# Score operands of four float attention layers: from a rearrangement through DRAM to 0/1 products on TensorE, copied out by ScalarE

## The chip, the cores and the metric

One core of a Trainium2 chip runs the whole program. The metric is the device time of one execution in microseconds (us); less is better. The median of three runs of the kernel before is 521.39 us (518.12 to 523.13).

## The reference

Two batches of 512 rows of 128 numbers pass through a chain of six attention layers with two feed-forward blocks between them:

- a1, a2: attention whose q, k, v and probabilities are rounded to 8 bits, 16 heads of 8. a1 attends to the rows themselves, a2 to a context of 77 rows.
- ff0: a gated feed-forward block.
- l1 (77 context rows, 16 heads), sa (the 512 rows themselves, causal, 16 heads), ca (77 context rows, 16 heads), then the feed-forward block ff2, and l3 (77 context rows, 8 heads of 16, causal). These four are the float layers.

For each head of a float layer:

```
q = x @ Wq (+ bq);  k = ctx @ Wk (+ bk);  v = ctx @ Wv (+ bv)
p = softmax(scale * q @ k.T)        # per head, over the keys
x = layernorm(x + concat(p @ v) @ Wo)
```

All of it is float32. The scores q @ k.T are computed from bf16 operands: the kernel splits q and k into three bf16 parts each (high, middle, low: PARTS) and stacks six products of parts along the contraction: six blocks of head-width rows.

## The kernel before, in words

A planner in the same file (class `Plan`) writes the order of every engine's work ahead of time. Each step has a cost, steps it comes after, a landing time and perhaps a place in PSUM to take and give back; a table of numbers (`BONUS`) shifts the urgency of steps. The order on each engine is then fixed, and an engine that waits holds back all that is planned behind it. The two batches, b0 and b1, go through the layers side by side, so that one's serial stretches lie beside the other's work. Where the planner sees a gap on TensorE it puts in matmuls of constants that nobody reads (`fill`, line 959).

PSUM has three pairs of banks (`PAIR0` to `PAIR2`, the last also used as two halves) and two single banks (`MB`, `PV`). Scores, rows, tiles, keys/values and feed-forward chunks take pairs.

The life of one float layer and batch:

1. `turn`, `take`, `project` (976, 1552, 996) give q in PSUM; `kv` (1119 to 1128) gives k and v.
2. The split: `high` on ScalarE (1619, 1621) and `low`, `middle`, `lower` on VectorE (1420, 1432, 1439) write the three bf16 parts into PARTS, 128 partitions of head dimensions.
3. Rearrangement: the score matmuls need, for each head, the six blocks of its 8 (or 16) dimensions on partitions 0 to 95 and the heads side by side in the free dimension. SyncE's `part` (877) writes each part to DRAM, and `stack` (899), after all three, reads DRAM back into QS (inside BIG) and KS in three runs of blocks. In all 48 writes and 48 reads for four layers, two operands and two batches. `stack` also waits until the layer before has used its operands.
4. Groups of four heads: `rows` (1147, mask 1151) computes scores with queries on partitions, `row_max` (1475 to 1482) takes the maxima, `shift` (1495, 1497), `shift_turn` (1163), `shift_take` (1631) and `shift_stack` (906, a DMA) place minus the maxima as two more contraction rows at partitions 96 and 97; `tile` (1179, mask 1182) computes the shifted scores with keys on partitions; `tile_exp` (1659) exponentiates them; `sum` (1198) multiplies by the values; `group`, `return`, `divided` (1665, 1210, 1505 to 1510) bring the result back.
5. `out` (1076), `add`, layer norm (`stats`, `root`, `center`, `final`: 1253 to 1303, root on GpSimd at 1694).

`rows` of a layer wait for all six reads of `stack` at their first matmul:

```
Tensor.first((name, b, "rows"), stacked["k", b].at(name), stacked["q", b].at(name))
```

Of the kernel before, what the change touches and what calls it, by code (L numbers as in the profile page):

```python
# [21 lines left out]
F32 = mybir.dt.float32  # L22
BF16 = mybir.dt.bfloat16
F16 = mybir.dt.float16
ALU = mybir.AluOpType
# [3 lines left out]
P = 128  # L29
# [15 lines left out]
PARTS_ORDER = {"q": (0, 1, 2), "k": (2, 1, 0)}  # L45
RUNS = ((5, 0, 2, 1), (3, 0, 1, 2), (0, 0, 0, 3))
BLOCKS = 6
GROUP = 4
SHIFT_ROW = 96
# [86 lines left out]
for L_ in FLOAT_LAYERS:  # L136
    L_.row_steps = ([(0, 0)] if L_.self_attention else []) + [(c, p) for c in range(L_.self_attention, L_.chunks)
                                                             for p in range(2)]
    L_.tile_steps = [(k, p) for k in range(L_.key_tiles) for p in range(2) if (k, p) != (3, 1)]
# [7 lines left out]
PROJECTS = [(w, "a1", b) for b in range(B) for w in "kqv"] + [(w, "a2", b) for w in "kvq" for b in range(B)]  # L147
UNIT_STEPS = ("scores", "max", "exp", "recip", "factor", "round", "rest", "ptrans", "pttake", "pv")
# [12 lines left out]
    ('', 'sa_o', 0): -7, ('', 'sa_o', 1): 9, ('', 'sa_x', 0): 222, ('', 'sa_x', 1): 96, (0, 'ca', 0): -178,  # L161
# [1642 lines left out]
```

## Time and profile before

| | us |
|---|---|
| median of 3 runs | 521.39 (518.12 to 523.13) |
| the profiled execution's own time | 521.01 |
| its span, first to last instruction | 519.2 |
| TensorE matmuls busy, mean granted clock | 429.3 (83%), 0.938 |
| VectorE busy | 363.7 (70%) |
| ScalarE busy | 300.8 (58%) |
| GpSimd busy | 171.6 (33%) |

The quantised layers take the first 205 us or so, the float layers the rest. The busy share of TensorE holds the matmuls of constants at line 959. A granted clock of 1.00 in a stretch is 2.4 GHz, 0.50 is 1.2 GHz. Where an engine waited for several semaphores the view names one of them; "issue" means that it names none.

### The profile page before, as it was taken

The numbers are of one execution on the slowest core, as the hardware profiler recorded it, in microseconds if no ns is written. First come the engines' busy times: TensorE is split into PE (matmuls) and PEld (weight loads), VectorE is DVE, ScalarE is ACT, GpSimd is POOL, SyncE is SP. The second block draws the span as 40 slices with busy tenths as digits, with TensorE's granted clock in tenths as the row PEclk, the third lists the DMA queues.
The fourth block names the chain that finished last, engine by engine and source line by source line (L and its number), as shares of the span: only waits on it lengthen the run. The fifth ranks groups of instructions, "written<-read, shape, count | busy, mean of one in ns | idle before, by whom it ended". The sixth has DMA issues, their size and how long they took to land.

```text
span 519.2 us, 11568 instructions
## 1 busy us (share of the span) xinstructions
PE 429.3 (83%) x4098; PEld 280.8 (54%) x4098; DVE 363.7 (70%) x868; ACT 300.8 (58%) x810; POOL 171.6 (33%) x335
## 2 busy tenths in 40 slices
PE   5978788878788779998896499999996779998793
PEld 4645455555456565663544255665665535567561
DVE  4899999999988686463565298983145625696374
ACT  2897989888999995228290016258851237500422
POOL 1378888888887886200000000000000000120000
PEclk9999999999999999999799599999999658999867
DMA  7798000000000000214007226000005120004301
GB/s 235 258 360 195 7 16 9 9 1 2 2 3 1 3 3 1 61 32 95 3 11 129 44 62 124 3 3 2 5 13 106 43 53 8 17 10 91 93 3 40
DMA packets 15189, 27.96 MB, mean 54 GB/s; under 512 B 5594, under 2 KB 12778, under 8 KB 13994
## 3 DMA queue, kind: packets, MB, share of 16 engines
q1 hardware_dynamic: 15132, 27.22, 20.6%
q8 instruction: 33, 0.54, 0.5%
q14 instruction: 24, 0.20, 0.1%
HBM read 21.89 MB, written 4.81 MB: 51 GB/s over the span
## 4 chain that ended last, share of the span: by engine, by line
PE 30%; DVE 10%; DMA 8%; issue 8%; POOL 6%; ACT 3%; SPq 1%; POOLq 0%; DVEq 0%; ACTq 0%
PE PVb L1198 6%; POOL SCRATCH L1735 5%; PE PAIR L1147 4%; PE PAIR L1179 4%; DVE NM L1479 4%; DMA k_parts_sa<-PARTS 2%; DMA BIG<-MT 2%; PE MBb L1105 1%; PE PAIR L1092 1%; PE PAIR L1210 1%; DMA BIG<-q_parts_ca 1%; ACT SCRATCH L1659 1%; PE PAIR L959 1%; PE MBb L1210 1%; DMA BIG<-q_parts_sa 1%
## 5 line engine op out<-in xcount | busy, mean ns | idle before, releaser
L1735 POOL TENSOR_SCALAR SCRATCH<-EB,RW 128x512 f16<-128x512 f32 (+1 forms) x224 | 122.9, 549 | 18.8 <-PE PAIR L1043 0.9
L1589 ACT ACTIVATE EB<-PAIR,NM 128x512 f32<-128x512 f32 (+1 forms) x256 | 126.2, 508 | 4.0 <-ACT NM L1577 0.7
L1694 POOL TENSOR_TENSOR RS<-VE,HALF 128x4 f32<-128x4 f32 x16 | 16.6, 1036 | 298.3 <-DVE VE L1263 179.5
L1343 DVE TENSOR_REDUCE MX<-PAIR 128x2 f32<-128x1024 f32 x64 | 77.5, 1212 | 1.5 <-PE PAIR L1022 1.2
L1147 PE MATMUL PAIR<-KS,BIG 96*128 96x77 bf16 (+4 forms) x422 | 48.5, 255 | 29.9 <-DMA KS<-k_parts_sa 11.6
L959 PE MATMUL PAIR<-MASK,IDB 128*128 128x256 bf16 x453 | 60.9, 281 | 4.9 <-DMA MASK<-in_masks_c 4.9
L1043 PE MATMUL PAIR<-IDH,SCRATCH 128*128 128x128 f16 (+1 forms) x640 | 49.3, 220 | 11.1 <-POOL SCRATCH L1735 5.9
L1378 DVE TENSOR_SCALAR SCRATCH<-PAIR 128x1024 bf16<-128x1024 f16 (+1 forms) x80 | 54.3, 680 | 4.5 <-PE PAIR L1043 4.3
L1479 DVE TENSOR_REDUCE NM<-PAIR 128x2 f32<-128x1024 f32 (+2 forms) x43 | 40.3, 981 | 22.1 <-PE PAIR L1151 22.0
L1147 PEld LDWEIGHTS PAIR<-KS,BIG 96*128 96x128 bf16 x422 | 29.3, 114 | 48.4 <-issue 24.8
L1482 DVE TENSOR_REDUCE NM<-PAIR 128x8 f32<-128x616 f32 x40 | 30.4, 794 | 35.6 <-PE PAIR L1147 35.4
L1179 PE MATMUL PAIR<-BIG,KS 98*77 98x512 bf16 (+4 forms) x186 | 49.4, 353 | 5.8 <-DMA BIG<-MT 2.8
L1589 ACT ACTIVATION_READ_ACCUMULATOR EB<-PAIR,NM 128x1 f32 x256 | 52.5, 205 | 0.0
L959 PEld LDWEIGHTS PAIR<-MASK,IDB 128*128 128x128 bf16 x453 | 44.0, 101 | 13.6 <-DMA MASK<-in_masks_c 4.9
L1043 PEld LDWEIGHTS PAIR<-IDH,SCRATCH 128*128 128x128 f16 (+1 forms) x640 | 37.0, 101 | 21.3 <-POOL SCRATCH L1735 19.4
L1659 ACT ACTIVATE EB<-PAIR 77x1024 f32<-77x1024 f32 (+3 forms) x45 | 38.0, 900 | 16.4 <-PE PAIR L1179 9.7
L1022 PE MATMUL PAIR<-BIG,SCRATCH 128*128 128x512 bf16 x128 | 43.2, 382 | 4.2 <-ACT EB L1589 2.3
L1659 ACT ACTIVATE SCRATCH<-PAIR 77x1024 f32<-77x1024 f32 (+3 forms) x44 | 37.6, 907 | 9.4 <-PE PAIR L1182 8.9
L1552 ACT COPY HT<-MBb 128x512 f32<-128x512 f32 x15 | 8.8, 590 | 52.8 <-PE MBb L976 52.8
L1665 ACT COPY OP<-PVb 128x512 f32<-128x512 f32 x28 | 16.3, 584 | 35.6 <-PE PVb L1198 35.6
L1062 PE MATMUL PVb<-SCRATCH 128*128 128x8 bf16 x512 | 22.5, 168 | 13.6 <-DVE SCRATCH L1378 13.6
L1062 PEld LDWEIGHTS PVb<-SCRATCH 128*128 128x128 bf16 x512 | 17.8, 97 | 28.8 <-DVE SCRATCH L1378 28.4
(153 smaller groups left out, 754.7 us busy)
## 6 DMA issues: line engine op xcount, KB each, us to landing
BIG<-in_zeros_c SPq DMA_DIRECT2D x1, 2048.0 KB, 8.4
V<-in_v_c SPq DMA_DIRECT2D x1, 2048.0 KB
BIG<-in_zeros_c SPq DMA_DIRECT2D x1, 1792.0 KB, 8.5
KS<-in_zeros_c SPq DMA_DIRECT2D x1, 1536.0 KB
q_parts_l<-PARTS SPq DMA_DIRECT2D x12, 128.0 KB, 1.7
BIG<-q_parts_l SPq DMA_DIRECT2D x4, 384.0 KB
Rrows<-in_rows SPq DMA_DIRECT2D x1, 1024.0 KB, 11.7
BIG<-q_parts_l SPq DMA_DIRECT2D x4, 256.0 KB
```

The lines of the kernel that those rows point to most:

```text
L959: pe.matmul(bank[:, 0:2 * P], IDB[:, :], MASK[:, :, :], start=True, stop=True)
L1022: ins = pe.matmul(pair_of(("scores", g))[:, i, :], q, KBD[:, b, heads[i], :], start=True, stop=True)
L1043: last = pe.transpose(th[0:L.key_rows, m * P:(m + 1) * P], PQ[:, g % NR, i, j * width:(j + 1) * width], IDH[:, :])
L1062: last = pe.matmul(o, ptv[:, c:c + P], VI[:, b, j, h * DH0:(h + 1) * DH0], start=(j == 0), stop=(j == QT - 1))
L1147: last = pe.matmul(out, QS[0:SHIFT_ROW, b, h, t * P:(t + 1) * P], keys_of(L, b)[0:SHIFT_ROW, h, 0:n], start=True, stop=not masked)
L1179: last = pe.matmul(out, keys_of(L, b)[0:r, h, k * P:k * P + kn], QS[0:r, b, h, lo:SEQ], start=True, stop=not L.causal)
L1343: ins = dve.tensor_reduce(MX[:, g % NR, 0:2], banks[:, :, :], AX_X, ALU.max)
L1378: dve.tensor_scalar(PT[0:kn, g % 2, :], half_of(("ptrans", g))[0:kn].bitcast(F16), ROUND_HALF + 255.0, ROUND_HALF, ALU.min, ALU.subtract). ...
L1479: ins = dve.tensor_reduce(NM[:, b, i % 2, heads, c], src[:, :, 0:(c + 1) * P], AX_X, ALU.max, negate=True)
L1589: ins = act.activation(E[:, r, bank, at:at + L.keys], banks[:, bank, at:at + L.keys], ACT.Exp, bias=NM0[:, r, i:i + 1], scale=Scalar.scale ...
L1659: act.activation(dst, src, ACT.Exp, scale=L.scale).then_inc(*tile_exp_ready.tick((name, b, i, k, p)))
L1735: ins = pool.tensor_scalar(PQ[:, r, bank, at:at + L.keys], E[:, r, bank, at:at + L.keys], RW[:, r, i:i + 1], ROUND_HALF, ALU.mult, ALU.add)
```

## The change

The DRAM tensors, `part` and `stack` are gone. In their place stand two kinds of steps, 52 of each:

- `select` on TensorE: PARTS, 32 partitions at a time (m = 0 and 1 take two neighbouring bands of 32, into the two banks of a pair), is multiplied by a 0/1 matrix that copies each head's dimensions to the six blocks, summing three products (one for each part) in PSUM. With 512 columns a step is 6 matmuls; there are 40 of these. With 77 columns a step is 12 matmuls; there are 12 of these.
- `lay` copies the pair from PSUM to QS or KS as bf16. `LAY_ENGINE` sends all of them to ScalarE. For the keys of 16-head layers a step is two copies, one for even and one for odd heads.

For layers with 16 heads a column of QS now holds two heads, at partitions 0 to 47 and 64 to 111; KS holds one head a column with zeros where the other head lies, so SHIFT_ROW moves from 96 to 112 and four shift rows follow. The zeros of KS come from two memsets on GpSimd (`clear`) instead of a 1.5 MB DMA. The 0/1 matrices are loaded (`load` 5) into the half of BIG that is free once batch 0's a1 scores are done. l3's `shift_stack` is two DMAs instead of one. The weights' columns are no longer permuted on the host. The whole BONUS table is replaced, so the planned order of all steps may differ; neither the table nor the orders are shown here.

```diff
-PARTS_ORDER = {"q": (0, 1, 2), "k": (2, 1, 0)}
-RUNS = ((5, 0, 2, 1), (3, 0, 1, 2), (0, 0, 0, 3))
+BLOCK_PARTS = {"q": (0, 1, 2, 0, 1, 0), "k": (2, 1, 0, 1, 0, 0)}
 BLOCKS = 6
 GROUP = 4
-SHIFT_ROW = 96
+SHIFT_ROW = 112
 SHIFT_PARTS = 2
 SUM_COL = 16
...
+    L_.lays = {w: [(hf, s) for hf in range(2) for s in range(2 if w == "q" or L_.self_attention else 1)] for w in "qk"}
+    L_.half = (lambda i: i // 2) if L_.H == H0 else (lambda i: i)
...
+LAY_ENGINE = {("q", True, 0, 0): "ACT", ("q", True, 0, 1): "ACT", ("q", True, 1, 0): "ACT", ("q", True, 1, 1): "ACT",
+              ("k", True, 0, 0): "ACT", ("k", True, 0, 1): "ACT", ("k", True, 1, 0): "ACT", ("k", True, 1, 1): "ACT",
+              ("k", False, 0, 0): "ACT", ("k", False, 1, 0): "ACT"}
...
...
+        for b in range(B):
+            self.step("POOL", ("clear", b), b, 2.6, [])
+        self.steps["load", 4]["after"] += [("clear", b) for b in range(B)]
+        self.step("SP", ("load", 5), 0, 0.6, [("scores", BASE["a1", 0] + len(A1.units) - 1)], landing=6.0)
...
+        after = [("load", 5)] if L is L1 else self.tiles(BEFORE[L.name], b)
+        if L is L1 and w == "q":
             after.append(("scores", BASE["a1", b] + len(A1.units) - 1))
-        for part, source in enumerate(("high", "middle", "lower")):
-            self.step("SP", ("part",) + key + (part,), b, 0.58, [(source,) + key], landing=1.80)
-        for part in range(3):
-            self.step("SP", ("stack",) + key + (part,), b, 0.38,
-                      [("part",) + key + (part,)] + after, landing=2.3 if n < P else 3.0)
-        self.parts_left[w] = [("part",) + key + (part,) for part in range(3)]
+        for hf, s in L.lays[w]:
+            self.step("PE", ("select",) + key + (hf, s), b, 0.85 if n == SEQ else 0.60,
+                      [("lower",) + key, ("load", 5)], take="pair")
+            engine = LAY_ENGINE[w, n == SEQ, hf, s]
+            halves = 2 if w == "k" and L is not L3 else 1
+            cols = 2 * SEQ if n == SEQ else 4 * CTX
+            self.step(engine, ("lay",) + key + (hf, s), b,
+                      halves * (0.14 + 0.00074 * cols if engine == "ACT" else 0.12 + 0.00104 * cols),
+                      [("select",) + key + (hf, s)] + after, give=("select",) + key + (hf, s))
+        self.parts_left[w] = [("select",) + key + step for step in L.lays[w]]
...
+        SEL = BIG[:, 0, H0 // 2:H0, :].rearrange("p h c -> p (h c)")[:, 0:24 * SHIFT_ROW]
...
+        def column_of(L, h):
+            return h // 2 if L.H == H0 else h
...
+        def selector(L, w, slot, part):
+            return SEL[:, :].rearrange("p (g s t m) -> p g s t m", g=4, s=2, t=3)[
+                :, 2 * (L is L3) + "qk".index(w), slot, part, :]
+        def laid_from(w, name, b, hf, s):
+            L, pair = LAYERS[name], pair_of(("select", w, name, b, hf, s))
+            if w == "q":
+                dst = QS[0:SHIFT_ROW, b, 4 * hf:4 * hf + 4, :].rearrange("p (m s) c -> p m s c", s=2)[:, :, s, :]
+                return [(dst, pair[0:SHIFT_ROW])]
+            if L is L3:
+                dst = KS[0:SHIFT_ROW, b, 4 * hf:4 * hf + 4, 0:CTX].rearrange("p (m s) c -> p m s c", m=2)
+                return [(dst, pair[0:SHIFT_ROW, :, 0:2 * CTX].rearrange("p m (s c) -> p m s c", s=2))]
+            found = []
+            for odd, rows in ((0, slice(0, 64)), (1, slice(64, SHIFT_ROW))):
+                heads = KS[rows, b, 8 * hf:8 * hf + 8, 0:L.keys].rearrange("p (m s x) c -> p m s x c", m=2, s=2)[
+                    :, :, :, odd, :]
+                if L.self_attention:
+                    found.append((heads[:, :, s, :], pair[rows]))
+                else:
+                    found.append((heads, pair[rows, :, 0:2 * CTX].rearrange("p m (s c) -> p m s c", s=2)))
+            return found
+        def keys_free(engine, w, name, b, hf, s):
+            engine.wait_ge(*selected.at((w, name, b, hf, s)))
+            if LAYERS[name] is not L1:
+                engine.wait_ge(*shifted_scores_ready.at((BEFORE[name].name, b)))
+            elif w == "q":
+                engine.wait_ge(*scores_ready.at((BASE["a1", b] + len(A1.units) - 1, 1)))
+            else:
+                engine.wait_ge(*cleared.at(b))
...
+                    nc.sync.wait_ge(*scores_ready.at((BASE["a1", 0] + len(A1.units) - 1, 1)))
+                    load(SEL[:, :], selectors, loaded_selectors)
                 else:
                     load(W[:, 8:, :], weights[:, 8:, :], loaded_float)
                     load(V1[:, :, :, :, :].rearrange("p b k h c -> p (b k h c)"),
                          v_c.partition_broadcast(P).rearrange("p a n -> p (a n)"), loaded_float)
-                    load(KS[BLOCKS * DH0:SHIFT_ROW, :, :, :].rearrange("p b h c -> p (b h c)"),
-                         zeros_c.partition_broadcast(SHIFT_ROW - BLOCKS * DH0).rearrange("p a n -> p (a n)"),
-                         loaded_float)
-                    load(KS[SHIFT_ROW:SHIFT_ROW + SHIFT_PARTS, :, :, :].rearrange("p b h c -> p (b h c)"), ones_c,
+                    nc.sync.wait_ge(*cleared.at(B - 1))
+                    load(KS[SHIFT_ROW:SHIFT_ROW + 2 * SHIFT_PARTS, :, :, :].rearrange("p b h c -> p (b h c)"), ones_c,
                          loaded_float)
...
+                sp, L, src = nc.sync, LAYERS[name], MT[0:SHIFT_PARTS * GROUP, b, i % 2, :]
+                done = shift_stacked[b][i % 2]
+                if L is L3:
+                    for m in range(2):
+                        rows = slice(SHIFT_ROW + SHIFT_PARTS * m, SHIFT_ROW + SHIFT_PARTS * (m + 1))
+                        sp.dma_start(QS[rows, b, GROUP * i:GROUP * (i + 1), :].rearrange("r (q m) c -> r q m c", m=2)[
+                            :, :, m, :], MT[GROUP * m:GROUP * (m + 1), b, i % 2, :]).then_inc(*done.tick((name, i), 16))
+                else:
+                    sp.dma_start(QS[SHIFT_ROW:SHIFT_ROW + 2 * SHIFT_PARTS, b, 2 * i:2 * i + 2, :], src).then_inc(
+                        *done.tick((name, i), 16))
...
+            def select(w, name, b, hf, s):
+                pe, L, key = nc.tensor, LAYERS[name], ("select", w, name, b, hf, s)
+                n = SEQ if w == "q" else L.keys
+                banks, i = pair_of(key), "qk".index(w)
+                Tensor.first("selectors", loaded_selectors.at("all"))
+                Tensor.claim(PLAN.place[key], (laid_by_scalar if LAY_ENGINE[w, n == SEQ, hf, s] == "ACT" else
+                                               laid_by_vector).at((w, name, b, hf, s)))
+                for slot in [s] if n == SEQ else range(2):
+                    at = 0 if n == SEQ else slot * n
+                    for part in range(3):
+                        if part:
+                            Tensor.first((w, name, b, part), parts_ready.at((w, name, b, part)))
+                        else:
+                            Tensor.first((w, name, b, part), high_ready.at((w, name, b)))
+                        for m in range(2):
+                            rows = slice(32 * (2 * hf + m), 32 * (2 * hf + m + 1))
+                            last = pe.matmul(banks[0:SHIFT_ROW, m, at:at + n], selector(L, w, slot, part)[rows],
+                                             PARTS[rows, i, part, 0:n], start=(part == 0), stop=(part == 2))
+                last.then_inc(*selected.tick((w, name, b, hf, s)))
+                selected.tick((w, name, b), 0)
...
-                Tensor.first((name, b, "rows"), stacked["k", b].at(name), stacked["q", b].at(name))
+                half = L.half(i)
+                for w in "kq":
+                    for engine, laid in (("ACT", laid_by_scalar), ("DVE", laid_by_vector)):
+                        events = [(w, name, b, *step) for step in L.lays[w]
+                                  if step[0] == half and LAY_ENGINE[(w, w == "q" or L.self_attention) + step] == engine]
+                        if events:
+                            Tensor.first((name, b, "rows", w, half, engine), last_of(laid, events))
...
-                        last = pe.matmul(out, QS[0:SHIFT_ROW, b, h, t * P:(t + 1) * P],
-                                         keys_of(L, b)[0:SHIFT_ROW, h, 0:n], start=True, stop=not masked)
+                        last = pe.matmul(out, QS[0:SHIFT_ROW, b, column_of(L, h), t * P:(t + 1) * P],
+                                         KS[0:SHIFT_ROW, b, h, 0:n], start=True, stop=not masked)
...
-                kn, lo, r = L.key_rows, L.first_query(k), SHIFT_ROW + SHIFT_PARTS
+                kn, lo, r = L.key_rows, L.first_query(k), SHIFT_ROW + 2 * SHIFT_PARTS
...
+                if w in Vector.parts_left:
+                    dve.wait_ge(*selected.at(Vector.parts_left[w]))
...
-                    act.wait_ge(*parts_in_dram[w, at, 0].at(left))
+                    act.wait_ge(*selected.at((w, left, at)))
...
+            def lay(*step):
+                keys_free(nc.scalar, *step)
+                for dst, src in laid_from(*step):
+                    ins = nc.scalar.copy(dst, src)
+                ins.then_inc(*laid_by_scalar.tick(step))
...
+            def clear(b):
+                nc.gpsimd.memset(KS[:, b, :, :].rearrange("p h c -> p (h c)").bitcast(F32), 0.0).then_inc(
+                    *cleared.tick(b))
...
+    for dim in range(D):
+        for i, w in enumerate("qk"):
+            for block, part in enumerate(BLOCK_PARTS[w]):
+                h, d = dim % 32 // DH0, dim % DH0
+                selectors[dim, 0, i, h // 2, part, 64 * (h % 2) + DH0 * block + d] = 1.0
+                selectors[dim, 1, i, dim % 32 // L3.dh, part, L3.dh * block + dim % L3.dh] = 1.0
```

## Rows read from the trace of the kernel before

**Rows 1.** The page's busy part: each engine's busy us, share, instructions.

```profile
PE 429.3 (83%) x4098; PEld 280.8 (54%) x4098; DVE 363.7 (70%) x868; ACT 300.8 (58%) x810; POOL 171.6 (33%) x335
```

**Rows 2.** Waits, 200 to 519 us: waiter, releaser: total us, times, longest.

```profile
PE PAIR L1147 <- DMA KS<-k_parts_sa: 11.6, 1, 11.6
PE PAIR L1147 <- issue: 9.9, 4, 3.0
PE PAIR L1147 <- DMA BIG<-q_parts_ca: 5.5, 1, 5.5
```

**Rows 3.** Timeline of TensorE: start, us, line, operation, shapes, count, idle before.

```profile
293.05 0.61 PE L1147 MATMUL PAIR<-KS,BIG 96*128 96x512 bf16 x1 [11.60 <-DMA KS<-k_parts_sa]
...
404.18 1.72 PE L1147 MATMUL PAIR<-KS,BIG 96*128 96x77 bf16 x24 [5.45 <-DMA BIG<-q_parts_ca]
...
422.08 1.20 PE L1147 MATMUL PAIR<-KS,BIG 96*128 96x77 bf16 x16 [2.97 <-issue]
...
493.67 0.22 PE L1147 MATMUL PAIR<-KS,BIG 96*128 96x77 bf16 x1 [2.46 <-issue]
```

**Rows 4.** Timeline of SyncE's queue: when reads of DRAM were issued.

```profile
415.06 1.32 SPq L899 DMA_DIRECT2D BIG<-q_parts_ca  x2
...
487.42 1.97 SPq L899 DMA_DIRECT2D BIG<-q_parts_l  x2
```

**Rows 5.** Chain that ended last, pieces in order of time: start, us, what.

```profile
275.54 0.69 DVE PARTS L1439
...
277.17 10.93 DMA k_parts_sa<-PARTS
...
288.16 4.84 DMA KS<-k_parts_sa
...
392.37 0.70 DVE PARTS L1439
...
397.74 6.30 DMA BIG<-q_parts_ca
```

**Rows 6.** Windows: us; busy PE, PEld, DVE, ACT, POOL; PEclk, DMA share, GB/s.

```profile
250.00:260.00 10.00, 9.58 (x85) 6.12 (x78) 6.59 (x18) 2.91 (x6) 0.00 (x0) 0.66 0.01 3
...
290.00:300.00 10.00, 6.95 (x37) 4.64 (x38) 4.78 (x5) 1.12 (x2) 0.00 (x0) 0.60 0.09 23
...
310.00:320.00 10.00, 9.54 (x105) 5.87 (x102) 9.76 (x15) 5.46 (x8) 0.00 (x0) 1.00 0.66 145
...
400.00:410.00 10.00, 5.82 (x48) 4.30 (x49) 4.14 (x8) 0.58 (x1) 0.00 (x0) 0.52 0.18 42
...
420.00:430.00 10.00, 7.92 (x55) 4.52 (x56) 4.20 (x10) 3.45 (x5) 0.00 (x0) 0.50 0.01 2
...
490.00:500.00 10.00, 7.41 (x67) 4.33 (x66) 4.36 (x10) 2.84 (x5) 0.00 (x0) 0.63 0.16 39
...
sum 320.00, PE 269.08 PEld 174.68 DVE 185.99 ACT 130.05 POOL 19.00; mean PE 8.41 PEld 5.46 DVE 5.81 ACT 4.06 POOL 0.59
```

**Rows 7.** Windows, 200 to 520 us, of line 959 (matmuls of constants) alone.

```profile
sum 320.00, PE 43.22 PEld 32.13; mean PE 1.35 PEld 1.00
```

**Rows 8.** Chain pieces on TensorE at full clock.

```profile
219.96 0.86 PE PAIR L1092 x2
...
225.96 0.30 PE PAIR L1147 x8
...
235.34 0.86 PE PAIR L1179 x4
...
244.70 0.99 PE PVb L1198 x8
```

**Rows 9.** Groups by shape: operands, shapes, count, busy us, mean ns, idle before.

```profile
L1659 ACT ACTIVATE EB<-PAIR 77x1024 f32<-77x1024 f32 x20 | 19.4, 1016 | 11.4 <-PE PAIR L1179 9.7 <-PE PAIR L1182 1.6
...
L1621 ACT CAST PARTS<-PAIR 128x512 bf16<-128x512 f32 x4 | 2.3, 587 | 4.2 <-PE PAIR L1119 2.6 <-PE PAIR L996 1.1 <-DVE PARTS L1432 0.4
...
L1735 POOL TENSOR_SCALAR SCRATCH<-EB,RW 128x512 f16<-128x512 f32 x128 | 89.1, 696 | 11.4 <-PE PAIR L1043 0.9
```

**Rows 10.** Timeline of GpSimd: the first layer norm's root.

```profile
5.33 1.02 POOL L1694 TENSOR_TENSOR RS<-VE,HALF 128x4 f32<-128x4 f32 x1 [4.44 <-DVE VE L1265]
```

More of the change, by code:

```diff
@@ L436, in group @@
                       (0.107 * c + 0.225) * heads / 2 if sa else 0.38 if L.causal else 0.30,
-                      [("stack", w, L.name, b, run) for w in "qk" for run in range(3)] + [older and ("shift",) + older],
+                      [("lay", w, L.name, b) + step for w in "qk" for step in L.lays[w] if step[0] == L.half(i)]
+                      + [older and ("shift",) + older],
                       take="bank" if sa and c < 2 else "pair")
@@ L690, in build @@
         MB = psum("MBb", [P, SEQ])
-        parts_dram = {(w, L.name, b): nc.dram_tensor(f"{w}_parts_{L.name}_{b}", [3, L.dh, L.H, SEQ if w == "q" else L.keys],
-                                                   BF16).ap()
-                      for w in "qk" for L in FLOAT_LAYERS for b in range(B)}
         loaded_x = [signal(f"loaded_x{b}") for b in range(B)]
@@ L789, in pair_of, with last_of @@
             return BANKS[("P0", "P1", "H0").index(PLAN.place[key][0])]
-        def keys_of(L, b):
-            flat = KS[:, b, :, :].rearrange("p h c -> p (h c)")
-            return flat[:, 0:L.H * L.keys].rearrange("p (h c) -> p h c", h=L.H)
+        def column_of(L, h):
+            return h // 2 if L.H == H0 else h
+        def last_of(signal, events):
+            return max([signal.at(e) for e in events], key=lambda r: r[1])
         def half_of(key):
@@ L1178, in tile @@
                         out = pair_of(key)[0:kn, m, lo:SEQ]
-                    last = pe.matmul(out, keys_of(L, b)[0:r, h, k * P:k * P + kn], QS[0:r, b, h, lo:SEQ],
-                                     start=True, stop=not L.causal)
+                    last = pe.matmul(out, KS[0:r, b, h, k * P:k * P + kn],
+                                     QS[0:r, b, column_of(L, h), lo:SEQ], start=True, stop=not L.causal)
                     if L.causal:
@@ L1441, in lower @@
                 dve.wait_ge(*parts_ready.last())
-                Vector.parts_left[w] = [parts_in_dram[w, b, part].at(name) for part in (1, 2)]
+                Vector.parts_left[w] = w, name, b
             parts_left = {}
+            def lay(*step):
+                keys_free(nc.vector, *step)
+                for dst, src in laid_from(*step):
+                    ins = nc.vector.tensor_copy(dst, src)
+                ins.then_inc(*laid_by_vector.tick(step))
             def values(name, b):
@@ L1623, in high, with lay @@
                 Scalar.parts_left[w] = name, b
+            def lay(*step):
+                keys_free(nc.scalar, *step)
+                for dst, src in laid_from(*step):
+                    ins = nc.scalar.copy(dst, src)
+                ins.then_inc(*laid_by_scalar.tick(step))
             def shift_take(name, b, i):
@@ L1782 @@
     head_mask = (r[:, None] // DH0 == np.arange(H0)[None]).astype(np.float32)
+    ones = np.zeros((2 * SHIFT_PARTS, B, H0, SEQ), bf)
+    selectors = np.zeros((D, 2, 2, 2, 3, SHIFT_ROW), bf)
+    for m in range(2):
+        ones[SHIFT_PARTS * m:SHIFT_PARTS * (m + 1), :, m::2] = 1.0
+    for dim in range(D):
[4 more added lines that the diff above has]
+                selectors[dim, 1, i, dim % 32 // L3.dh, part, L3.dh * block + dim % L3.dh] = 1.0
+    ones, selectors = ones.reshape(2 * SHIFT_PARTS, -1), selectors.reshape(D, -1)
     v = np.zeros((B * QT * H0, PAD), np.float32)
```

107 lines of the change are left out of this document (37 added, 70 removed), and 174 rows, old and new, of the table BONUS.

## The prediction, made before the changed kernel was run

> **What bounds the kernel now.** I read the page's busy part first. No engine is busy all the time: TensorE 83%, VectorE 70%, ScalarE 58% [rows 1], and TensorE's share holds matmuls that nobody reads. The windows of the float layers, 200 to 520 us, say more: TensorE is busy for 269.1 us of 320 [rows 6], of which 43.2 are constants [rows 7]. So real work is 225.9 us, and 94 us are idle or filled. Next the waits of that stretch: the first score matmuls (line 1147) waited 11.6 us once for the keys coming back from DRAM, 5.5 us once for queries, and 9.9 us four times for something the view calls "issue" [rows 2]. The timeline tells what that is: TensorE stops before batch 1's first scores until 422.08 and 493.67 [rows 3], and SyncE had issued the last reads of DRAM for them at 415.06 to 416.4 and 487.4 to 489.4 [rows 4], five to six microseconds earlier, about what a read took elsewhere (4.84 and 6.30 us [rows 5]). I take all six stops, 27.0 us, as the round trip through DRAM. The chain of waits has its worst one in order: the third part of sa's keys is done at 276.23, its write to DRAM takes 10.93 us, the read behind it 4.84, and the scores begin at 293.05 [rows 3, 5]. The granted clock is at 0.50 to 0.66, so at 1.2 GHz for much of the stretch, in and behind these stops [rows 6].
>
> **The change, part by part.** Durations come from the profiled execution, 521.0 us around a span of 519.2; the median of the runs is 521.4, so the sum from 521.0 can be read against either.
>
> *Removed: the stops.* sa, batch 0: parts complete at 276.2 [rows 5]. In the new form the four q copies can run while the k parts are still made (ScalarE has 7 us free there). Then the first k products, 0.65 us, and two k copies of 2.04 us (prices below), with landings: scores at about 282.5 instead of 293.05 if the planner puts the first half's copies first, 286.6 if all four come first. I take 10.5 us; the lower end is 6.5. ca, batch 0: parts complete at 393.1 [rows 5], then a product, two copies of 1.02 and landings: 396.5 instead of 404.18 [rows 3], 7.7 us. The four "issue" stops: 9.9 us. Their successors are short, since batch 1's parts were ready 5 us or more before these stops ended. Sum 28.1 us; ends 20 and 28.1. What is late next is the layer norm of the other batch and then plain TensorE and VectorE work.
>
> *Clock.* Windows at 0.50 to 0.66 add up to (1 - 0.66) x 20 + (1 - 0.60) x 20 + (1 - 0.52) x 20 + (1 - 0.50) x 20 + (1 - 0.63) x 20 = 41.8 us at half speed, in which TensorE is busy some 75% [rows 6]. At full speed that would give back up to 15.6 us of TensorE time. Other engines share the path there and some lulls have other causes, so I take 5; ends 0 and 12.
>
> *Added on TensorE.* 512 columns cost 0.215 us (four take 0.86 [rows 8]). A step of six costs 1.29 us one after another, or 0.65 if two on neighbouring bands of 32 rows run at once. The trace has no such pair. Its nearest row is line 1198, four float32 matmuls on 32 output columns each (two records a matmul), 0.99 us, where one float32 matmul of the same 512 columns takes 0.86 [rows 8]: parts of the array do work at once. By that I take 0.65, the end 1.29. The Trainium skill ("TensorE: Matmul & The Clock Gate", Part 3) says that matmuls with K = 32 on distinct row groups run concurrently, four of them 3.07 times faster; no row here shows rows of the array shared out, and by that rule the estimate would be near the same low end. 77 columns cost 0.0375 us (eight take 0.30 [rows 8]), so a step of twelve 0.23 to 0.45. Sum: 40 x 0.65 + 12 x 0.23 = 29 us, or 40 x 1.29 + 12 x 0.45 = 57 us.
>
> Where it lies: sa b0's 8 steps, ca b0's 4 and l3's 8 fall where TensorE now waits or multiplies constants, so cost 0 beyond the latency counted above; without that cover they would be 20 x 0.65 = 13. l1's 8 steps fall beside the feed-forward block, where TensorE is full: 5.2 on the path. sa b1's 8 fall into a stretch where TensorE and VectorE both stand at 95 to 98% [rows 6], with some constants among it: half, 2.6. ca b1's 4: half, 1.3. The key steps of ca: 4 x 0.23, 0.9. l1's key steps lie in the quantised layers. Sum 10.0.
>
> *Added on ScalarE.* 1024 elements a partition cost 1.02 us in an activation, and a bf16 cast of 512 0.59 [rows 9], so 32 q copies are 32.5 us, the 8 key steps of sa, two copies each, 16.3, the 12 short key steps (about 0.42 a copy, between 0 and 0.59) some 8: 57 us. ScalarE is busy 130 of 320 us in the float layers [rows 6], so it has room; it costs where copies stand ahead of exponentials that TensorE waits for. That is so for l1 b1, +2, and nearly not for sa, where VectorE's maxima are the tighter work while ScalarE is at 55% [rows 6]. The skill ("TensorEngine Tiling", PSUM Bottleneck) warns that after tiling the copies out of PSUM can become the bottleneck and advises both ScalarE and VectorE for them. That speaks against this change; it is the first rival below. In the quantised layers l1's four key steps need a pair that scores also use, and 3.4 us of ScalarE: +1.5, ends 0 and 4.
>
> *At no cost:* the split on VectorE is as before. 48 writes and 48 reads leave SyncE's queue, so the shift rows' DMAs no longer stand behind them: up to 2 us of gain, taken as 0. l3's two shift DMAs add an issue each, hidden by the gain just named. Contraction over 112 rows instead of 96 leaves columns and instructions as they are. *The memsets on GpSimd:* 4096 floats a partition each. Nearest row: 512 elements in 696 ns [rows 9], by which both take up to 11.1 us; nearly nothing is the other end. They stand ahead of the first root at 5.33 us [rows 10], so at the upper end all starts 6 us later. A memset reads nothing, so I take half the price, 2.8 us each; done at about 6.4, the root then ends 1.0 us later, and behind it VectorE still had the scalars to compute: 0 taken, 6 kept as an end.
>
> Sum: 521.0 - 28.1 - 5 + 10.0 + 2 + 1.5 = 501.4. I say 502.
>
> **The rivals.**
>
> *A, ScalarE's order eats it.* In the self-attention layer all key copies (8.2 us a batch) and query copies (4.1) stand in one queue with the exponentials. If the planner's order puts all of them ahead, sa b0 starts 4.1 us later, b1's twelve microseconds delay b0's exponentials by some 8, and in ca and l3 two copies too many stand in front twice, 4: 502 + 16 = 518. For it: 2.04 us a key step against 0.65 of products. Against: ScalarE's low share there.
>
> *B, slower: TensorE becomes the bound.* Its place is the 32 steps without cover plus the serial price. If the pairs do not run at once, 20 uncovered steps of 1.29 and 12 of 0.45 are 31 us on the path, the clock gains nothing, ScalarE's terms stay at 3.5, and the starts lengthen by 3 more: 521 - 28 + 31 + 3.5 + 3 = 530.5. It decides as soon as uncovered product time passes the 28 us of stops. For it: windows at 95% and more [rows 6]. Against: line 1198 shows tiles at work together, and 43 us of constants can give way.
>
> *C, more gain.* Batch 1 moves up with batch 0 in sa and ca, since its turns and projections are planned behind the first scores; the clock returns 12 and the constants give way to products: 521 - 28 - 12 + 5 + 3.5 = 489.5.
>
> *D, the trips were partly hidden.* With the stops gone another wait takes half their place (layer norm chains, the late start from the memsets): 502 + 10 = 512.
>
> **How the numbers follow.** Chances: forecast 0.50, A 0.15, B 0.13, C 0.11, D 0.11. The predicted time is 502. The range: from 490 (C at its middle, the clock's and stops' better ends) to 522 (A with a little more); B lies outside, and a bit of C. The forecast's own range is 494 to 510. One per cent of the time, 5.2 us, is about what can be told from no change. Faster than 515.8: forecast, C, nearly all D, a third of A: 0.75. Within: the rest of A and the edge of D and B: 0.12. Slower than 526.6: 0.13.
>
> **What would show it.** In the changed profile the first scores of each float layer start without a wait on DMA; a product step of six takes 0.65 to 0.8 us and not 1.3; the copies read 1.0 us; the hole of 281 to 293 us is gone, with sa's first scores some 5 to 7 us after the last k part; the windows at half clock are fewer; the quantised layers end within 2 us of where they do. Wrong would be: product steps at 1.3 us, exponentials late behind copies with TensorE idle, GpSimd's first root after 8 us, or new stops as long as the old ones.

## The result, and the profile after

The changed kernel takes 497.59 us (median of 4 runs, 496.83 to 499.48), the kernel before in the same comparison 522.26 (518.12 to 523.41): a ratio of 0.9547, interval 0.9486 to 0.9607. The forecast was 502. The profiled execution of the changed kernel took 497.36 around a span of 495.6, at a mean granted clock of 0.980 (before: 0.938).

The page's busy part, and the clock and the DMA line of its 40 slices, answer to [rows 1]. ScalarE gained 51.5 us of work and matmuls lost 9:

```profile
PE 420.2 (85%) x4191; PEld 263.2 (53%) x4212; DVE 368.2 (74%) x868; ACT 352.3 (71%) x878; POOL 180.0 (36%) x337
...
PEclk9998999899999999999999989999999989999997
DMA  7809301000000000000000000000000000000001
```

The clock of the kernel before in its 40 slices, for comparison; the low stretches behind the stops are nearly gone:

```profile
PEclk9999999999999999999799599999999658999867
```

Windows of the changed kernel (columns as in [rows 6]), then line 983 alone, which is now the line of the constants:

```profile
280.00:290.00 10.00, 7.70 (x63) 4.63 (x59) 7.25 (x22) 8.05 (x8) 1.04 (x1) 0.83 0.01 2
...
320.00:330.00 10.00, 9.56 (x95) 5.09 (x94) 1.57 (x6) 9.96 (x13) 0.00 (x0) 1.00 0.00 1
...
400.00:410.00 10.00, 9.54 (x85) 4.89 (x83) 6.06 (x15) 8.09 (x12) 0.00 (x0) 0.94 0.01 3
...
sum 300.00, PE 267.32 PEld 160.45 DVE 189.47 ACT 181.82 POOL 22.73; mean PE 8.91 PEld 5.35 DVE 6.32 ACT 6.06 POOL 0.76
```

```profile
sum 296.00, PE 15.78 PEld 10.95; mean PE 15.78 PEld 10.95
```

Before, real work of TensorE was 225.9 us in the 320 from 200 us on, and 94 us were idle or constants [rows 6, 7]. Now it is 267.3 - 15.8 = 251.5 in the 296 up to the end, and 44.5 are left over. So TensorE works 26 us more, and 50 us of idle time and constants are gone. The products in this stretch alone are some 33 us (their groups are shown with the account of the prediction), so all other work takes some 8 us less; running at full clock for more of the time would do that, but no run takes it apart. In the window of 400 to 410 us, where it was busy for 5.82 us at a clock of 0.52, it is busy for 9.54 at 0.94 (with other steps in it, since all is earlier by then).

The timeline around sa's first scores, engines picked (columns as in [rows 3]); the first row is the third part of the keys:

```profile
277.95 0.69 DVE L1491 TENSOR_TENSOR PARTS<-REM,PARTS 128x512 bf16<-128x512 f32 x1
...
279.60 1.50 PE L1172 MATMUL PAIR<-PARTS,BIG 32*112 32x512 bf16 x18
...
280.50 6.12 ACT L1688 CAST KS<-PAIR 64x1024 bf16<-64x1024 f32 x6 [0.86 <-PE PAIR L1172]
...
282.57 0.85 PE L1172 MATMUL PAIR<-PARTS,BIG 32*112 32x512 bf16 x6 [1.47 <-ACT KS L1688]
...
284.82 0.38 PE L1199 MATMUL PAIR<-KS,BIG 112*128 112x512 bf16 x1 [0.74 <-ACT KS L1688]
```

The parts are complete at 278.64 and the scores begin 6.2 us later; before, it was 16.8. What stood between them was a write and a read [rows 5]. What stands there now are 24 product matmuls (four steps), four copies on ScalarE, and a wait of 1.47 us for a pair of banks that ScalarE had not copied out yet.

How far the gain reached is best told by milestones: the start of certain steps, the same in each kernel, on ScalarE's timeline. The changed kernel is shown as it ran once more beside the experiments, at 499.49 us; two experiments that are told below have their columns too:

| start on ScalarE, us | before | changed | round trip left out | constants at the stops |
|---|---|---|---|---|
| l1, b0: q is split (quantised layers over) | 213.5 | 214.7 | 214.3 | 214.5 |
| l1: last group | 273.7 | 274.5 | 274.0 | 274.5 |
| sa, b0: last group | 372.4 | 346.8 | 359.2 | 371.5 |
| sa, b1: last group | 388.0 | 391.0 | 374.8 | 387.1 |
| ca: last group | 448.6 | 434.8 | 424.9 | 444.9 |
| l3, b1: q is split | 483.2 | 466.4 | 456.2 | 477.8 |
| l3: last group | 509.9 | 488.3 | 478.2 | 501.2 |

At the end of sa the changed kernel is 3 us behind: the earlier scores of batch 0 bring that batch's end forward by 26 us and batch 1's by nothing. With the round trip left out and the order as before, both batches end sa 13 us earlier, so what eats the gain in sa is the products, the copies and the new order. 14 us of gain show at the end of ca, whose batch 0 now stands beside the end of sa; 3 more come by l3's q split and 5 in l3.

### The profile page after: what moved, and what is told of

Read it like the earlier page. It is cut to its first block, busy times and chain, and to the rows that moved or that the text cites. A ratio compares the mean times of both kernels' runs of the same rounds, so it can differ in the third digit from the quotient of the medians.

```text
span 495.6 us, 11807 instructions
## 1 busy us (share of the span) xinstructions
PE 420.2 (85%) x4191; PEld 263.2 (53%) x4212; DVE 368.2 (74%) x868; ACT 352.3 (71%) x878; POOL 180.0 (36%) x337
## 4 chain that ended last, share of the span: by engine, by line
PE 36%; DVE 22%; ACT 19%; issue 13%; POOL 8%; DMA 1%; POOLq 0%; DVEq 0%; ACTq 0%
ACT EB L1648 9%; PE PVb L1250 7%; DVE MX L1395 6%; POOL SCRATCH L1806 5%; PE PAIR L1231 4%; PE PAIR L1199 4%; PE PAIR L1172 3%; ACT BIG L1688 2%; DVE NM L1541 2%; DVE NM L1538 2%; ACT NM L1636 2%; ACT EB L1725 2%; POOL RS L1765 2%; PE PAIR L1129 1%; DVE SCRATCH L1430 1%
## 5 line engine op out<-in xcount | busy, mean ns | idle before, releaser
L1765 POOL TENSOR_TENSOR RS<-VE,HALF 128x4 f32<-128x4 f32 x16 | 17.8, 1115 | 264.7 <-DVE VE L1315 160.1
L1538 DVE TENSOR_REDUCE NM<-PAIR 128x2 f32<-128x1024 f32 (+2 forms) x44 | 41.1, 977 | 14.6 <-PE PAIR L1203 13.5
L1231 PE MATMUL PAIR<-BIG,KS 116*77 116x512 bf16 (+4 forms) x186 | 48.5, 348 | 3.6 <-ACT BIG L1688 1.0
L1067 PEld LDWEIGHTS PAIR<-IDH,SCRATCH 128*128 128x128 f16 (+1 forms) x640 | 38.9, 104 | 20.5 <-POOL SCRATCH L1806 15.6
L1199 PE MATMUL PAIR<-KS,BIG 112*128 112x77 bf16 (+4 forms) x424 | 43.4, 233 | 5.8 <-ACT BIG L1688 2.5
L1046 PE MATMUL PAIR<-BIG,SCRATCH 128*128 128x512 bf16 x107 | 39.8, 393 | 9.0 <-ACT EB L1648 6.2
L1688 ACT CAST BIG<-PAIR 112x1024 bf16<-112x1024 f32 x32 | 31.2, 1019 | 17.9 <-PE PAIR L1172 17.8
L983 PE MATMUL PAIR<-MASK,IDB 128*128 128x256 bf16 x241 | 33.5, 283 | 4.9 <-DMA MASK<-in_masks_c 4.9
L1172 PE MATMUL PAIR<-PARTS,BIG 32*112 32x512 bf16 (+1 forms) x384 | 34.7, 325 | 3.2 <-ACT KS L1688 1.5
L1199 PEld LDWEIGHTS PAIR<-KS,BIG 112*128 112x128 bf16 x424 | 24.6, 100 | 23.0 <-ACT BIG L1688 5.3
L1636 ACT ACTIVATE NM<-MX,QSc 128x2 f32<-128x2 f32 (+1 forms) x80 | 24.2, 302 | 12.4 <-DVE MX L1395 11.4
## 6 DMA issues: line engine op xcount, KB each, us to landing
BIG<-in_zeros_c SPq DMA_DIRECT2D x1, 2048.0 KB, 12.7
```

The source lines that it names most:

```text
L1067: last = pe.transpose(th[0:L.key_rows, m * P:(m + 1) * P], PQ[:, g % NR, i, j * width:(j + 1) * width], IDH[:, :])
L1172: last = pe.matmul(banks[0:SHIFT_ROW, m, at:at + n], selector(L, w, slot, part)[rows], PARTS[rows, i, part, 0:n], start=(part == 0), stop= ...
L1199: last = pe.matmul(out, QS[0:SHIFT_ROW, b, column_of(L, h), t * P:(t + 1) * P], KS[0:SHIFT_ROW, b, h, 0:n], start=True, stop=not masked)
L1231: last = pe.matmul(out, KS[0:r, b, h, k * P:k * P + kn], QS[0:r, b, column_of(L, h), lo:SEQ], start=True, stop=not L.causal)
L1538: ins = dve.tensor_reduce(NM[:, b, i % 2, heads, c], src[:, :, 0:(c + 1) * P], AX_X, ALU.max, negate=True)
L1688: ins = nc.scalar.copy(dst, src)
```

## The experiments

**The round trip left out of the kernel before.** The parts are not written, and the reads fetch zeros without waiting for them; the first scores wait for the third part itself, and for these reads. All orders are as before.

```diff
+                return
                 sp, L = nc.sync, LAYERS[name]
...
-                sp.wait_ge(*parts_in_dram[w, b, parts - 1].at(name))
...
+                src = zeros_c[:, 0:L.H * n].partition_broadcast(parts * L.dh).rearrange("p a n -> p (a n)")
...
-                Tensor.first((name, b, "rows"), stacked["k", b].at(name), stacked["q", b].at(name))
+                Tensor.first((name, b, "rows"), stacked["k", b].at(name), stacked["q", b].at(name),
+                             parts_ready.at(("k", name, b, 2)), parts_ready.at(("q", name, b, 2)))
```

> The kernel before with the round trip through DRAM taken out and nothing in its place: the parts are not written to DRAM, the reads into QS and KS fetch zeros as soon as the layer before is done with them, and the score matmuls wait for the third part instead (so the scores are those of zeros). Theory (the stops at the first scores were the round trip, 28 us, and the low clock in and behind them some more): 480 to 490 us, and the distance to the changed kernel, 8 to 17 us, is what the products and copies cost on the path. Rival (the trips were partly hidden behind other waits): 500 us or more, and the changed kernel's gain came mostly from its new order.

Measured: 489.5 us (489.3 to 491.23) against 523.37, ratio 0.9375 (0.931 to 0.944), clock 0.981, as the theory had it. So writing the parts and waiting for them costs 33.9 us, standing still and clock together. That includes the shift rows' DMAs, which no longer stand behind the writes: TensorE waited 2.8 us for them before and 0.4 here. It does not include all of the trip, since the reads are still there. Three first scores, one each of l1, ca and l3, still stand still, 5.7 us in all; the waits of this kernel:

```profile
PE PAIR L1148 <- issue: 5.7, 3, 2.3
```

The longest is that of ca's batch 1, until 399.17 us. Its third part was complete at 390.94 and the last two reads of zeros were issued at 392.26 to 393.2, so the reads are what was left to wait for. Of the 27.0 us of stops, 21.3 are gone here.

**The changed kernel again**, on the same chip:

> The changed kernel as it is, for comparison on the same chip. Every theory: 497 to 499 us, ratio 0.955.

Measured: 499.49 (498.61 to 499.68), ratio 0.955 (0.9486 to 0.9615). It is 10.0 us above the kernel without the trip. That is what products, copies, memsets and the new order leave on the path together, less what the 5.7 us of stops, which the changed kernel has not, cost the other: between 10.0 and some 15.7, if they count in full.

**Three products on one band of rows first.** In a step two neighbouring bands of 32 rows take turns, matmul by matmul. If they only ran at the same time because of that, this would part them.

```diff
-                    for part in range(3):
+                    for m in range(2):
+                        for part in range(3):
...
```

> The changed kernel with the loops of a product step exchanged, so that the three matmuls on one band of 32 rows come before the three on the other. Where the pairs run at once now (12 matmuls in 1.47 us, 0.74 a step), a step should take about 1.2 us. Theory (pairs run at once, and roughly half of all product time is on the path): TensorE busy up by 18 to 22 us, time 505 to 511. Rival B (TensorE is the bound and all of it counts): 515 to 520. Rival (products hidden): under 501.

Measured: 498.09 (497.68 to 498.37), ratio 0.9529 (0.9465 to 0.9593), so no difference; the theory's 505 to 511 us did not come. Two steps take what they took; the timeline of the changed kernel, and of this one:

```profile
321.02 1.47 PE L1172 MATMUL PAIR<-PARTS,BIG 32*112 32x512 bf16 x12 [0.16 <-ACT EB L1725]
```

```profile
320.74 1.47 PE L1172 MATMUL PAIR<-PARTS,BIG 32*112 32x512 bf16 x12 [0.16 <-ACT EB L1725]
```

This order did not make the bands wait for each other, so it does not tell what a step costs without the overlap. The next one does.

**Both products of a pair on the same rows.** The query products take other rows: l1 the same band of 32 for both banks, sa 64 rows, ca all 128; l3 is left alone. The scores are then other numbers.

```diff
                             rows = slice(32 * (2 * hf + m), 32 * (2 * hf + m + 1))
+                            if (w, name) == ("q", "l1"):
+                                rows = slice(64 * hf, 64 * hf + 32)
+                            elif (w, name) == ("q", "sa"):
+                                rows = slice(64 * hf, 64 * hf + 64)
+                            elif (w, name) == ("q", "ca"):
+                                rows = slice(0, P)
```

> The changed kernel with other rows in three layers' query products (so the scores are of other numbers): in l1 both matmuls of a pair use the same band of 32 rows, in sa both contract over the same 64 rows, in ca over all 128; l3 stays. Exchanging the loops did not lengthen a step (0.74 us for six). Theory 1 (two bands work at once even when the three matmuls on one come first): l1, sa and ca steps take 1.3 us, l3's 0.74. Theory 2 (a matmul over 32 rows passes its 512 columns in about 0.11 us by itself): l1 stays at 0.74, sa and ca take 1.3 or something between. Theory 3 (every bf16 matmul of this form takes that): all at 0.74. The whole time is of no interest.

Measured once: 514.48 us, clock 0.964. TensorE's timeline of this kernel, l1, sa, ca and l3 in order:

```profile
222.50 2.79 PE L1178 MATMUL PAIR<-PARTS,BIG 32*112 32x512 bf16 x12
...
285.89 1.50 PE L1178 MATMUL PAIR<-PARTS,BIG 64*112 64x512 bf16 x6
...
423.17 5.39 PE L1178 MATMUL PAIR<-PARTS,BIG 128*112 128x512 bf16 x24 [0.44 <-ACT EB L1731]
...
473.51 2.81 PE L1178 MATMUL PAIR<-PARTS,BIG 32*112 32x512 bf16 x24
```

The first stretch is two steps and takes 2.79 us, where two steps took 1.47. The last is four untouched steps in 2.81, beside four in 5.39 on all rows. So a step costs some 1.4 us without the overlap and 0.7 with it, as theory 1 had it. 24 steps are 0.65 us longer each, some 15.6 us of TensorE's time. The end is 14.9 us later than the changed kernel's, and 3.8 of that was there before the first of these steps (l1's q split at 218.4 instead of 214.7), of unknown cause. The rest, 11.1, is 71% of 15.6: by the milestones 3.9 of 5.2 in l1, 5.0 of 5.2 in sa, 2.2 of 5.2 in ca. It is one run, so the shares are rough; but most of the TensorE time that was added in l1 and sa is on the path.

**Copies on VectorE.** First all of them, then every second one; the other steps keep their order, and a moved copy is put where its planned start lies.

```diff
+_moved = [k for k in PLAN.order["ACT"] if k[0] == "lay"]
+PLAN.order["ACT"] = [k for k in PLAN.order["ACT"] if k not in _moved]
+PLAN.order["DVE"] = sorted(PLAN.order["DVE"] + _moved, key=lambda k: PLAN.start[k])
+LAY_ENGINE = {k: "DVE" for k in LAY_ENGINE}
```

> The changed kernel with all copies out of PSUM on VectorE, each at the place in VectorE's order that its planned start gives; the orders of the other engines as they were. Theory (ScalarE has room and VectorE bounds the start of sa): slower than on ScalarE, 503 to 515 us. Rival A (copies on ScalarE hold back exponentials): faster, 488 to 495.

```diff
+LAY_ENGINE = {k: "DVE" if (k[3] if k[1] else k[2]) else "ACT" for k in LAY_ENGINE}
...
```

> The changed kernel with every second copy on VectorE (the second slot of each half; for 77 keys the second half), placed as in the run before, so that the copies of one layer's start run on two engines at once. Theory (TensorE's own work bounds the layers, and starts are a small part): 494 to 499 us, at most 3 better. Rival A, with the rule to use both engines (copies are the bottleneck of the starts): 486 to 492.

Measured: 540.59 us with all (538.49 to 541.47; ratio 1.0332, 1.0287 to 1.0378) and 518.88 with half (518.1 to 524.26 in 10 runs; 0.9968, 0.9927 to 1.0009). Both are slower than any range that stood in the expectations; the sign of the first was as the theory had it, and the second met neither theory nor rival. Groups by shape: the copies on VectorE in the half kernel, and on ScalarE in the changed one:

```profile
L1507 DVE CAST BIG<-PAIR 112x1024 bf16<-112x1024 f32 x16 | 19.6, 1224 | 13.2 <-PE PAIR L1177 8.1 <-issue 4.8
```

```profile
L1688 ACT CAST BIG<-PAIR 112x1024 bf16<-112x1024 f32 x32 | 31.2, 1019 | 17.9 <-PE PAIR L1172 17.8
```

One copy is 0.2 us slower there, 3.3 us over the 16 query copies on VectorE, which does not explain the 20. Windows of 285 to 330 us, sa's first groups: changed kernel, half, all.

```profile
285.00:330.00 45.00, 42.84 (x376) 24.97 (x375) 31.55 (x53) 30.85 (x40) 0.38 (x1) 0.96 0.01 2
```

```profile
285.00:330.00 45.00, 38.52 (x293) 23.09 (x291) 37.61 (x54) 15.30 (x23) 0.00 (x0) 0.85 0.01 2
```

```profile
285.00:330.00 45.00, 35.22 (x258) 19.90 (x259) 40.33 (x64) 8.11 (x13) 1.04 (x1) 0.77 0.00 1
```

VectorE rises from 31.6 to 37.6 and 40.3 us of 45 while ScalarE falls to 15.3 and 8.1, and TensorE gets fewer matmuls done (376, 293, 258) at a clock of 0.96, 0.85, 0.77. In this stretch VectorE takes the row maxima, and a pair of banks is free for the next scores only after them. The waits of the half kernel in the stretch name it:

```profile
PE PAIR L1204 <- DVE NM L1543: 2.5, 1, 2.5
PE PAIR L1204 <- DVE KS L1507: 1.6, 1, 1.6
PE MBb L1204 <- DVE NM L1539: 1.4, 1, 1.4
```

In the changed kernel TensorE's waits for VectorE come to 0.7 us there. By the milestones the half kernel is 1.0 us ahead at the end of l1, 12.7 behind at the end of sa and 18.5 behind at l3's last group, so most of the loss comes in sa. The orders were laid out for copies on ScalarE, so this prices the move with the order held, not the best plan with VectorE.

**Memsets after the second root.**

```diff
+_pool = PLAN.order["POOL"]
+for _b in range(B):
+    _pool.remove(("clear", _b))
+_at = _pool.index(("root", "ln1", 1)) + 1
+_pool[_at:_at] = [("clear", _b) for _b in range(B)]
```

> The changed kernel with its two memsets on GpSimd moved behind the second layer norm's root, all other orders as they were. The memsets (3.5 us each) made the first root start at 8.0 us instead of 5.3, and the first score products came 1.5 us later. Theory: ratio to before 0.951 or 0.952 against 0.955, 1.5 to 2 us less than the changed kernel. Rival (the delay is made up later, since other waits bound the quantised layers): no difference, within 0.5 us.

Measured: 505.42 us (502.81 to 506.94, 6 runs), ratio 0.9669 (0.9633 to 0.9704): slower than the changed kernel by 6 us, which neither theory nor rival had. The timeline of this kernel: GpSimd, VectorE, TensorE.

```profile
10.87 6.96 POOL L1762 MEMSET KS<- 128x4096 f32 x2
...
10.95 7.53 DVE L1331 TENSOR_SCALAR N<-X,MV,RS 128x128 f32<-128x128 f32 x4 [1.13 <-POOL RS L1770]
...
18.54 0.66 PE L1005 MATMUL PAIR<-IDF,N 128*128 128x128 f32 x4 [3.92 <-DVE N L1331]
```

Four normalisations on VectorE, 1.1 us in the kernel before, stand still until the memsets end. What follows is late: l1's q split starts at 221.6 instead of 214.7. By the end of the execution shown (503.32 us) 3.7 of these 6.9 us are left; by the medians it is 6, and the difference stays open. In the changed kernel the memsets lie earlier and hold up less. Its GpSimd and its VectorE, from the execution at 499.6 us:

```profile
0.95 6.96 POOL L1757 MEMSET KS<- 128x4096 f32 x2
...
8.01 1.02 POOL L1765 TENSOR_TENSOR RS<-VE,HALF 128x4 f32<-128x4 f32 x1
```

```profile
4.92 3.01 DVE L1317 TENSOR_SCALAR VE<-MV 128x4 f32<-128x4 f32 x1
...
9.07 1.12 DVE L1326 TENSOR_SCALAR N<-X,MV,RS 128x128 f32<-128x128 f32 x4 [0.15 <-POOL RS L1765]
```

Before, that four-column operation took 0.17 us and the normalisation began at 7.37. So here the memsets cost 1.7 us at the start. The normalisation was held through both memsets, from 10.95 until after 17.83, and not only through the one that was under way. The Trainium skill ("SBUF — State Buffer", Who interferes with whom) says that VectorE's `tensor_scalar` in its two-port mode and GpSimd share a pair of ports under an exclusive lock, so that the later one waits for the whole instruction; the 7.53 us against 1.11 agree, though no row names the mode.

**Constants ahead of the six stops.** The kernel before, with 95, 46, 22 and three times 18 matmuls of constants more ahead of the late first scores; nothing waits less.

```diff
...
+for _n, _b, _count in (("l1", 1, 18), ("sa", 0, 95), ("ca", 0, 46), ("ca", 1, 22), ("l3", 0, 18), ("l3", 1, 18)):
+    _k = next(k for k in PLAN.order["PE"] if k[:3] == ("rows", _n, _b))
+    _was = PLAN.fill.get(_k)
+    if _was:
+        PLAN.fill[_k] = _was[0], _was[1] + _count
...
```

> The kernel before with more matmuls of constants ahead of the six first scores that waited for DRAM (95 for sa's batch 0, 46 for ca's, 18 to 22 for the others, at 0.107 us each, less than each stop), so that TensorE does not stand still there and the stops stay as long. Theory (the low clock behind the stops cost about 5 us of the difference): 514 to 519 us, mean granted clock 0.96 or more instead of 0.94. Rival (the low clock cost 10 us or more): under 512. Rival (nothing): 521 to 524.

Measured: 508.54 us (507.98 to 512.27), ratio 0.9731 (0.9691 to 0.977), clock 0.984. The theory of 5 us (514 to 519) did not come, the rival of 10 us or more did. TensorE's timeline of this kernel and its windows behind two stops:

```profile
279.79 12.83 PE L978 MATMUL PAIR<-MASK,IDB 128*128 128x256 bf16 x116
293.60 0.39 PE L1166 MATMUL PAIR<-KS,BIG 96*128 96x512 bf16 x1 [0.98 <-DMA KS<-k_parts_sa]
```

```profile
400.00:410.00 10.00, 8.30 (x106) 6.40 (x104) 5.86 (x13) 1.74 (x3) 0.00 (x0) 1.00 0.24 59
420.00:430.00 10.00, 9.86 (x103) 5.71 (x100) 5.46 (x13) 5.52 (x8) 0.00 (x0) 0.90 0.01 2
```

The scores start at 293.6, no sooner than at 293.05 [rows 3], but at 0.38 us each instead of 0.61, and the two windows are at 1.00 and 0.90 instead of 0.52 and 0.50 [rows 6]. The low clock behind the stops had cost about 14 us (2.7% of 522; 12 to 16 by the interval). The execution shown is the longest of the five, 512.27 us, and gains 8.7 on the one of the kernel before; the milestones above are its own, and so show less than the median does.

**The tables.** The change replaced `BONUS` too. So: the changed kernel with the old table, the kernel before with the new one, and both with `BONUS = {}`, so that neither kernel has a table made for it.

> The changed kernel with the table of urgencies (BONUS) of the kernel before, so that the planner orders the steps by the old table. Theory (the gain comes from the mechanism, the table is worth a few us): 500 to 508 us. Rival (the new order brought most of the gain): 515 us or more.

> The kernel before with the changed kernel's table of urgencies. The changed kernel with the old table took 531.6 us, 33 more than with its own. Theory 1 (each table fits only its own kernel, and the mechanism is worth its 24 us at equally fitting tables): 535 to 560 us, so that at the new table the changed kernel leads by far. Theory 2 (the new table is simply the better one, and the mechanism worth nothing or less): 490 to 505 us.

> The kernel before with an empty table: the planner goes by path lengths alone, so neither kernel has a table that fits. Read against a_zero. Theory 1: 550 to 600 us, and above a_zero by 10 to 30. Theory 2: equal to a_zero within 5 us or below it.

> The changed kernel with an empty table. Theory 1 (the mechanism is worth about what was forecast whatever the table): 530 to 580 us and 10 to 30 below b_zero. Theory 2 (the gain is the new table's): no lower than b_zero.

| us, ratio to the kernel before (interval) | old table | no table | new table |
|---|---|---|---|
| kernel before | 519 to 523 | 537.37, 1.0351 (1.0269 to 1.0433) | 553.73, 1.0667 (1.0577 to 1.0756) |
| changed kernel | 531.56, 1.0173 (1.0104 to 1.0241) | 536.53, 1.0348 (1.0266 to 1.0429) | 497.6 to 499.5 |

The changed kernel with the old table (theory: 500 to 508) is slower than the kernel before. The new table is not simply the better one, since it costs the kernel before 6.7%: each table serves the kernel that it was made for and hurts the other. Without a table the theory had the changed kernel 10 to 30 us ahead, and that did not come: the two are equal, though the trips are gone in one: TensorE's stops of the kernel before without a table, three of them here, have no counterpart over 1.2 us in the changed one without a table.

```profile
306.91 0.59 PE L1049 MATMUL PAIR<-KS,BIG 96*128 96x512 bf16 x1 [5.58 <-issue]
...
325.03 0.26 PE L1049 MATMUL MBb<-KS,BIG 96*128 96x128 bf16 x1 [6.44 <-issue]
...
427.68 0.55 PE L1049 MATMUL PAIR<-KS,BIG 96*128 96x77 bf16 x6 [5.28 <-DMA BIG<-q_parts_ca]
```

In that pair the changed kernel is 4.5 us ahead at the end of ca (459.3 against 463.8) and level at l3's q split (496.5 against 496.6). Its clock is 0.986 against 0.95, and between 206 and 535 us its TensorE is busy for 292.4 us with 41.3 of constants, the other's for 278.2 with 54.4: 27 us more real work. So products and copies take about what the stops gave (the products are 35 us of TensorE's time where they are shown below). Why the fitted order turns the same trade into 25 us, and an unfitted one into nothing, the runs do not settle.

## Why the prediction was right, and where it was not

**The sum was right; one term of it was far too small.** Predicted for the stops and the clock was 28.1 + 5 = 33.1; leaving the trips out gives 33.9. But constants at the stops alone give back about 14, so the clock was worth nearly three times the 5 that I took, past my end of 12 by most of its interval. The step that was mis-sized is "so I take 5": from 15.6 us that the shown windows gave at most, two thirds were struck off because other engines share the path, and nothing measured that. The five windows were not all either; 280 to 290 us stood at 0.72 and 410 to 420 at 0.84. The waiting, if the two add up, is then about 20 us in the kernel without the trips, and 21.3 of the 27.0 us of stops are gone there. So where the order is kept a stop counted nearly in full, and "I take all six stops" is not refuted: sa's first scores come 11.4 us earlier and both batches end sa 13.2 us earlier. The changed kernel has none of the six stops, so its gain from them can be up to 5.7 us more, and its costs up to 15.7 where 13.5 were summed. No run takes the two apart.

**That the total came so close is in part luck.** The sum has no term for the order. With the table that it had been reckoned from, the same change gives 531.6 us, outside the range; the 497.6 came with a table made for it, of which the prediction knew only that it was replaced.

**Products.** 0.65 to 0.8 us a step was right: 240 matmuls are 40 steps in 29.8 us by the group below, 0.745 each. The twelve short steps came out at the upper end, 5.4 us of 144 matmuls, 0.45 each instead of the 0.23 taken.

```profile
L1172 PE MATMUL PAIR<-PARTS,BIG 32*112 32x512 bf16 x240 | 29.8, 386 | 3.2 <-ACT KS L1688 1.5 <-ACT BIG L1688 0.7 <-ACT EB L1725 0.6
...
L1172 PE MATMUL PAIR<-PARTS,BIG 32*112 32x77 bf16 x144 | 5.4, 222 | 0.0
```

The Trainium skill ("TensorE: Matmul & The Clock Gate", Part 3) had matmuls of K = 32 on distinct bands of rows run at once, four of them 3.07 times faster; two bands here give 2.79 / 1.47 = 1.90 times. It agrees, and it holds also when three products of one band come in a row. The step on cover was too kind: "half" for sa b1 and ca b1 was nearly all in sa and some 40% in ca, by time that was added for both batches. Against that, products, copies and start together left 10.0 to 15.7 us where 10.0 + 2 + 1.5 had been summed; the new order is in that number and can't be taken out of it.

**Copies on ScalarE.** 1.02 us taken, 1.019 measured; rival A, a queue of copies ahead of the exponentials, did not come, and no wait of TensorE for a copy in the float layers is longer than 1.5 us. The page that I weighed against the change, of the Trainium skill ("TensorEngine Tiling (Array Packing)", PSUM Bottleneck), advises both engines. Here that made the kernel some 20 us slower, with the other orders held: VectorE was the tighter engine in sa. That was read rightly from [rows 6].

**Memsets.** 3.5 us each, not 2.8, and their price was not at the root alone. My mark for "wrong", a root after 8 us, came true (8.01), at a price of 1.7 us at the start and 1.1 at l1's q split, where I had taken 0 and kept 6 as an end. (The 1.1 is small beside the 3.8 us by which that milestone lay later in the kernel with other bands, for no known cause.) What I did not see is the mechanism: VectorE stands still beside them.

**Rivals.** B, TensorE as the bound, is a real mechanism: with the overlap taken away from 24 of 40 steps, the time is 514.5, of which 3.8 us have another cause. The overlap kept it off. D, that the trips were partly hidden, did not show: 21.3 us of stops gone were worth about 20 of waiting. C's 12 us of clock was nearer than my 5; the time lies between C and the forecast. No rival named what proved the largest risk: with the old table this same change is slower than the kernel before.

**To carry to other kernels.** Price a stop of TensorE twice, as waiting and as the clock behind it, and test the second alone with matmuls of constants before rebuilding the data path. Give a new step to the engine that has slack in that stretch, whatever engine copies faster on average. In a kernel with fixed orders the order is part of the change: compare with it refitted, and once without any table, before crediting the mechanism.

## What the runs showed of the hardware

- Six stops of TensorE, 27 us in all, cost about 14 us in clock beyond the waiting; matmuls that nobody reads, put into them, gave it back (ratio 0.9731).
- Two matmuls over 32 rows on neighbouring bands and into two banks run at once, in either order of issue: six of 512 columns in 0.735 us. With both on the same 32 rows, on 64 or on 128 they take 1.35 to 1.5.
- A memset of 4096 floats a partition on GpSimd takes 3.5 us, and VectorE's `tensor_scalar` on float32 in SBUF stands still beside it: beside two memsets in a row, 7.53 us for 1.11 of work.
- A ScalarE copy of 1024 floats a partition from PSUM to bf16 takes 1.02 us at 112 rows, and 1.00 at 64 or 48 rows; on VectorE 1.20 to 1.23.
